# Column maxima and row sums of an attention kernel folded on VectorE by 32x32 block transposes

## What was changed

For groups 0 to 6, the maximum and the sum over the partitions no longer pass through TensorE. VectorE transposes the 128x512 tile in 32x32 blocks, reduces each block's 32 elements, exchanges 64 and then 32 partitions with small copies (128x16 and less), and spreads the result by a block transpose that reads a broadcast. The last group (7) does this for the maximum, and keeps the old way for its sum. The spread maximum lies in SBUF (`mb`), so `subtract_max` now reads two SBUF operands where one was in PSUM. The first `running_sum` step, a copy of tile 0 into PSUM, is gone: the step for tile 1 adds tiles 0 and 1, both in SBUF. Bank 3 becomes the bank of the queries of groups 1 to 7, and the wait of a query for the output of two groups earlier goes away. The orders of all engines are written anew: keys and query of the next group but one are multiplied ahead of the projection of a group, products with the values come later, and weight splits move on GpSimd.

```diff
+    def q_bank(g):
+        return bank(3 if g else 6)
...
-        def row_max(g):
-            dve.wait_ge(mt_mm, g + 1)
-            dve.tensor_reduce(mrow[:, :], bank(B_M).rearrange("p (h n) -> p h n", h=GQ), AX.X, ALU.max)\
-               .then_inc(mr_s, 1)
+        def max_flip(g):
+            dve.wait_ge(mx_s, (KT - 1) * (g + 1))
+            fold_step(dve.transpose(flip[:, :], rmax[:, :]))
+
+        def sum_flip(g):
+            dve.wait_ge(sm_s, (KT - 1) * (g + 1))
+            fold_step(dve.transpose(flip[:, :], csum[:, :]))
+
+        def quadrant(op):
+            folded()
+            fold_step(dve.tensor_reduce(quad[:, :], flip[:, :].rearrange("p (b j) -> p b j", j=BLK), AX.X, op))
+
+        def halves(op):
+            folded()
+            dve.tensor_copy(swap[0:64, :], quad[64:128, :])
+            fold_step(dve.tensor_copy(swap[64:128, :], quad[0:64, :]))
+            folded()
+            fold_step(dve.tensor_tensor(pairs2[:, :], quad[:, :], swap[:, :], op))
+
+        def quarters(op):
+            folded()
+            for at, of in ((0, 32), (32, 0), (64, 96)):
+                dve.tensor_copy(swap[at:at + 32, :], pairs2[of:of + 32, :])
+            fold_step(dve.tensor_copy(swap[96:128, :], pairs2[64:96, :]))
+            folded()
+            fold_step(dve.tensor_tensor(full[:, :], pairs2[:, :], swap[:, :], op))
...
+        def max_spread(g):
+            folded()
+            dve.transpose(mb[:, :].rearrange("p (b j) -> p b j", j=BLK),
+                          full[:, :].unsqueeze(2).to_broadcast([P, NB, BLK])).then_inc(mb_s, 1)
...
+        def inverse_spread(g):
+            folded()
+            dve.transpose(rrow[:, :].rearrange("p (b j) -> p b j", j=BLK),
+                          full[:, :].unsqueeze(2).to_broadcast([P, NB, BLK])).then_inc(inv_s, 1)
 
         def subtract_max(g, b):
...
-            dve.tensor_tensor(part, part, bank(B_M)[0:n, :].unsqueeze(1)
+            dve.tensor_tensor(part, part, mb[0:n, :].unsqueeze(1)
                               .to_broadcast([n, len(STEPS[b]), QW]), ALU.subtract).then_inc(sub_s, 1)
...
-            if kt == 0:
+            so_far = sT[:, 0, :]
+            if kt == 1:
...
-                dve.tensor_copy(sum_bank(g), sT[:, 0, :]).then_inc(sm_s, 1)
-                return
...
-                    if k == 0:
-                        need(pe, o_split, g - 1)
-                product(bank(B_Q), [a[:, k, :] for a in xT], [w[:, k, :] for w in wq],
+                product(q_bank(g), [a[:, k, :] for a in xT], [w[:, k, :] for w in wq],
...
-        def max_transposes(g):
-            pe.wait_ge(mx_s, (KT - 1) * (g + 1))
-            need(pe, sub_s, len(STEPS) * g)
-            transposes([(bank(B_M)[:, h * TOK:(h + 1) * TOK], rmax[:, h * TOK:(h + 1) * TOK])
-                        for h in range(GQ)], mt_mm)
-
-        def max_spread(g):
-            pe.wait_ge(mr_s, g + 1)
-            transposes([(bank(B_M)[:, h * TOK:(h + 1) * TOK], mrow[:, h:h + 1].to_broadcast([P, P]))
-                        for h in range(GQ)], mb_mm)
```

More of the change, by code:

```diff
@@ L387, in _ @@
         x_rstds()
-        for i in range(0, 2):
-            split_wq(1, i)
-        split_wk(1)
         for g in range(KVH - 2):
             if g % 2 == 0:
[L394 to L398, removed]
+                split_wk(g + 1)
+                for i in range(0, 2):
+                    split_wq(g + 1, i)
+                for kt in range(0, 8):
                     p_lo(g, kt)
@@ L401, in _ @@
                     split_wq(g + 2, i)
+                for kt in range(8, 11):
+                    p_lo(g, kt)
                 split_wk(g + 2)
-                split_wv(g // 2 + 1)
-            else:
[L405 to L415, removed]
+                for kt in range(11, 13):
+                    p_lo(g, kt)
+                for i in range(0, 2):
+                    split_wo(g, i)
+                split_wv((g + 1) // 2 + 1)
+                for kt in range(0, 7):
+                    p_lo(g + 1, kt)
+                split_wo(g + 1, 0)
+                for kt in range(7, 9):
+                    p_lo(g + 1, kt)
+                split_wo(g + 1, 1)
+                for kt in range(9, 13):
+                    p_lo(g + 1, kt)
+            else:
+                pass
         g = KVH - 2
+        split_wk(g + 1)
         for i in range(0, 2):
-            split_wo(g, i)
-        for kt in range(0, 13):
+            split_wq(g + 1, i)
+        for kt in range(0, 7):
             p_lo(g, kt)
+        split_wo(g, 0)
+        for kt in range(7, 13):
+            p_lo(g, kt)
+        split_wo(g, 1)
         split_wo(g + 1, 0)
@@ L523, in _ @@
         for i in range(0, 4):
-            ctx_hi(*CTX_UNITS[i])
+            ctx_hi(0, i)
+        for i in range(0, 2):
+            ctx_hi(1, i)
         k_hi(0, 0)
-        for i in range(4, 6):
-            ctx_hi(*CTX_UNITS[i])
+        v_hi(0, 0)
         x_hi()
-        for i in range(0, 4):
-            first_wq_hi(i)
-        ctx_hi(*CTX_UNITS[6])
+        for k in range(0, 2):
+            first_wq_hi(k)
+        ctx_hi(2, 0)
+        for k in range(2, 4):
+            first_wq_hi(k)
@@ L532, in _ @@
+        ctx_hi(2, 1)
+        ctx_hi(3, 0)
+        q_copy(0)
+        tanh_gates()
         k_hi(0, 1)
[L533 to L536, removed]
+        ctx_hi(3, 1)
+        v_hi(0, 1)
         q_hi(0)
[L538 to L546, removed]
+        for kt in range(0, 3):
@@ L547, in _ @@
             evict(0, kt)
         v_hi(0, 2)
-        for kt in range(9, 13):
+        evict(0, 3)
+        for c in range(2, 4):
+            k_hi(0, c)
+        for kt in range(4, 10):
             evict(0, kt)
         v_hi(0, 3)
+        for kt in range(10, 13):
+            evict(0, kt)
+        for c in range(0, 2):
+            k_hi(1, c)
+        exp(0, 0)
+        q_copy(1)
+        exp(0, 1)
+        for kt in range(0, 2):
+            p_hi(0, kt)
+        k_hi(1, 2)
+        exp(0, 2)
@@ L553, in _ @@
+        for kt in range(2, 4):
+            p_hi(0, kt)
+        exp(0, 3)
+        p_hi(0, 4)
+        q_hi(1)
         for g in range(KVH - 2):
             if g % 2 == 0:
[L555 to L558, removed]
+                p_hi(g, 5)
+                k_hi(g + 1, 3)
+                for b in range(4, 6):
                     exp(g, b)
-                for kt in range(0, 2):
+                for kt in range(6, 8):
@@ L561, in _ @@
                     p_hi(g, kt)
[L562 to L568, removed]
-                    evict(g + 1, kt)
[L570 to L575, removed]
+                for kt in range(0, 3):
+                    evict(g + 1, kt)
@@ L576, in _ @@
+                p_hi(g, 8)
+                evict(g + 1, 3)
+                exp(g, 6)
                 v_hi((g + 1) // 2, 4)
-                for kt in range(6, 10):
-                    p_hi(g, kt)
+                for kt in range(4, 6):
+                    evict(g + 1, kt)
                 exp(g, 7)
+                p_hi(g, 9)
+                for u in range(5, 7):
+                    v_hi((g + 1) // 2, u)
+                evict(g + 1, 6)
                 p_hi(g, 10)
-                for kt in range(2, 4):
+                for kt in range(7, 11):
@@ L605, in _ @@
+                q_hi(g + 2)
+                k_hi(g + 2, 1)
+                for b in range(1, 3):
+                    exp(g + 1, b)
+                k_hi(g + 2, 2)
+                exp(g + 1, 3)
+            else:
+                for kt in range(0, 3):
                     p_hi(g, kt)
-                k_hi(g + 1, 3)
                 evict(g + 1, 0)
@@ L609, in _ @@
                 evict(g + 1, 1)
[L610 to L613, removed]
+                p_hi(g, 4)
+                k_hi(g + 1, 3)
+                p_hi(g, 5)
+                for b in range(4, 6):
+                    exp(g, b)
                 p_hi(g, 6)
                 evict(g + 1, 2)
+                for kt in range(7, 9):
+                    p_hi(g, kt)
+                for kt in range(3, 5):
+                    evict(g + 1, kt)
@@ L616, in _ @@
                 v_hi((g + 1) // 2, 0)
-                exp(g, 5)
-                p_hi(g, 7)
                 exp(g, 6)
-                evict(g + 1, 3)
-                p_hi(g, 8)
-                for kt in range(4, 6):
+                evict(g + 1, 5)
+                p_hi(g, 9)
+                evict(g + 1, 6)
+                exp(g, 7)
+                for kt in range(7, 9):
                     evict(g + 1, kt)
-                exp(g, 7)
-                evict(g + 1, 6)
+                p_hi(g, 10)
@@ L661, in _ @@
[L661 to L665, removed]
+                k_hi(g + 2, 0)
+                for b in range(0, 2):
+                    exp(g + 1, b)
+                k_hi(g + 2, 1)
+                o_hi(g)
+                p_hi(g + 1, 0)
+                for b in range(2, 4):
+                    exp(g + 1, b)
+                q_copy(g + 2)
+                k_hi(g + 2, 2)
+                for kt in range(1, 5):
```

(231 more changed lines are left out.)

427 lines of the change are left out of this document (147 added, 280 removed).

## The computation

```python
q = (layernorm(x) @ Wq + bq).reshape(B, L, NKV, G, HDIM)      # NKV = 8, G = 4, HDIM = 128
k, v = split(ctx @ Wkv + bkv)                                 # 1601 keys
scores = einsum('blkgd,bmkd->bkglm', q, k) * scale
attn = softmax(scores, axis=-1)                               # over the 1601 keys
o = einsum('bkglm,bmkd->blkgd', attn, v)
x = x + tanh(g_xattn) * (o @ Wo + bo)
# then x + tanh(g_ffn) * (layernorm(x) @ W_base.T + b_base + lora)
```

## Baseline

| what | value |
|---|---|
| time, median of 3 (lowest to highest) | 414.83 us (414.51 to 415.95) |
| span of the profiled execution, slowest core | 396.2 us (cores 391.6 to 396.2) |
| TensorE (PE) busy | 380.0 us, 96% |
| VectorE (DVE) busy | 287.3 us, 73% |
| GpSimd (POOL) busy | 269.2 us, 68% |
| ScalarE (ACT) busy | 227.7 us, 57% |
| PE transposes of `running_max` and from `row_max` | 32 and 32, mean 276 and 274 ns |
| PE transposes of `column_sum` and from `row_inverse` | 32 and 32, mean 273 and 273 ns |
| `row_max` and `row_sum` reductions on DVE | 8 and 8, mean 692 and 690 ns |
| `pT_lo` on POOL | 104, mean 1300 ns |
| busy from 85 to 130 us | PE 44.52, DVE 34.02, ACT 28.60, POOL 34.19 us |

### Profiler output for the unedited kernel

One profiled execution on the slowest core, in us unless ns is written; L12 is line 12 of the kernel. 1 busy time (PEld: TensorE's weight loads), 2 busy tenths in 40 slices (PEclk: granted clock), 3 DMA queues, 4 the chain that ended last, 5 costly groups with the idle time before them and its releaser, 6 DMA issues.

```text
span 396.2 us, 7418 instructions; the slowest of 8 cores (391.6 to 396.2 us)
## 1 busy us (share of the span) xinstructions
PE 380.0 (96%) x2145; PEld 330.6 (83%) x2145; DVE 287.3 (73%) x427; ACT 227.7 (57%) x384; POOL 269.2 (68%) x206
## 2 busy tenths in 40 slices
PE   7898999999999999999999999999999999989985
PEld 7897889977998889878998889878998889867772
DVE  1578669975697559975797559974897489989553
ACT  3264448853686428853686429852786348959400
POOL 3405616978299947978299957978389959669910
PEclk9999899999999999999999999999999999999999
DMA  7952020012400060012300061013300020250000
GB/s 187 300 199 101 28 108 19 10 55 74 153 12 2 1 213 10 19 53 90 136 18 0 0 214 28 1 55 115 124 2 1 2 106 3 77 218 2 0 2 26
DMA packets 7719, 27.38 MB, mean 69 GB/s; under 512 B 1152, under 2 KB 3200, under 8 KB 5504
## 3 DMA queue, kind: packets, MB, share of 16 engines
q1 hardware_dynamic: 7680, 26.92, 20.4%
HBM read 26.65 MB, written 0.26 MB: 68 GB/s over the span
## 4 chain that ended last, share of the span: by engine, by line
PE 80%; DVE 7%; issue 5%; ACT 3%; DMA 2%; POOL 1%; SPq 1%; DVEq 0%; ACTq 0%; POOLq 0%
PE psum L1096 26%; PE psum L1097 25%; PE psum L1098 25%; PE psum L1145 4%; DMA x_in<-in_x 2%; DVE running_max L762 1%; DVE ctx_lo L722 1%; DVE acc L821 1%; ACT scoresT L477 1%; POOL pT_lo L360 1%; DVE oT_lo L808 1%; ACT ctx_hi L439 1%; ACT pT_hi L508 1%; DVE psum L804 1%; DVE psum L790 0%
## 5 line engine op out<-in xcount | busy, mean ns | idle before, releaser
L360 POOL TENSOR_TENSOR pT_lo<-scoresT,pT_hi 128x512 fp32r<-128x512 f32 (+1 forms) x104 | 132.4, 1300 | 61.0 <-ACT pT_hi L508 60.6
L477 ACT ACTIVATE scoresT<-psum 128x512 f32<-128x512 f32 (+1 forms) x104 | 59.2, 594 | 37.8 <-PE psum L1098 31.9
L762 DVE TENSOR_TENSOR running_max<-psum,running_max 128x512 f32<-128x512 f32 (+1 forms) x88 | 60.5, 688 | 18.0 <-ACT scoresT L477 14.0
L508 ACT ACTIVATE pT_hi<-scoresT 128x512 fp32r<-128x512 f32 (+1 forms) x104 | 62.9, 628 | 17.9 <-PE psum L1098 15.8
L774 DVE TENSOR_TENSOR scoresT<-scoresT,psum 128x1024 f32<-128x1024 f32 (+1 forms) x64 | 63.7, 1012 | 7.2 <-PE psum L1145 7.2
L492 ACT ACTIVATE scoresT<-scoresT 128x1024 f32<-128x1024 f32 (+1 forms) x64 | 57.1, 895 | 16.2 <-DVE scoresT L774 16.0
L790 DVE TENSOR_TENSOR psum<-psum,scoresT 128x512 f32<-128x512 f32 x88 | 61.0, 694 | 3.5
L1096 PE MATMUL psum<-wv_hi,ctx_lo 128*128 128x256 f32 (+1 forms) x208 | 58.2, 280 | 0.0
L1097 PE MATMUL psum<-wv_lo,ctx_hi 128*128 128x256 f32 (+1 forms) x208 | 58.0, 279 | 0.0
L1098 PE MATMUL psum<-wv_hi,ctx_hi 128*128 128x256 f32 (+1 forms) x208 | 58.0, 279 | 0.0
L1096 PE MATMUL psum<-ctx_hi,wk_lo 128*128 128x402 f32 (+1 forms) x128 | 46.3, 362 | 3.9 <-DVE ctx_lo L722 3.9
(11 more groups left out here) (133 smaller groups left out, 716.0 us busy)
## 6 DMA issues: line engine op xcount, KB each, us to landing
wq_raw<-in_Wq SPq DMA_DIRECT2D x8, 1024.0 KB, 5.8
wo_raw<-in_Wo SPq DMA_DIRECT2D x7, 1024.0 KB, 5.9
wk_raw<-in_Wk SPq DMA_DIRECT2D x8, 256.0 KB, 2.6
wv_raw<-in_Wv SPq DMA_DIRECT2D x4, 512.0 KB, 3.7
ctx_raw<-in_ctxT SPq DMA_DIRECT2D x4, 402.0 KB, 11.0
last_wo_raw<-in_Wo SPq DMA_DIRECT2D x1, 1024.0 KB, 6.1
WbT<-in_WbT SPq DMA_DIRECT2D x1, 1024.0 KB, 8.5
ctx_raw<-in_ctxT SPq DMA_DIRECT2D x4, 201.0 KB, 5.3
```

Source lines behind the costliest of these rows:

```text
L360: pool.tensor_tensor(lo[0:n, :], sT[0:n, kt, :], f32(hi[0:n, :]), ALU.subtract)\
L477: act.activation(sT[0:n, kt, :], bank(kt % S_RING)[0:n, :], ACT.Copy).then_inc(s_ev, 1)
L508: act.activation(p_slot(g, kt)[0][0:n, :], sT[0:n, kt, :], ACT.Copy).then_inc(p_hi_s, 1)
L762: dve.tensor_tensor(rmax[0:n, :], bank(kt % S_RING)[0:n, :], so_far, ALU.max).then_inc(mx_s, 1)
```

## On the chip

Change in run time: +10.5%.

| | before | changed |
|---|---|---|
| time, median of 5 runs each | 414.83 us | 457.66 us |
| ratio to before, 95% interval | | 1.1051 (1.1011 to 1.1092) |
| span of the profiled core | 396.2 us | 456.1 us |
| mean granted clock of TensorE on that core | 0.994 | 0.918 |

Each is therefore given as a ratio to the kernel before on its own chip (taken over all their runs, it differs by up to 0.004 from the quotient of the two medians); 0.01 of ratio is about 4 us of the first chip's time. The times in the expectations were worked out against 414.83 us, and are compared as ratios too.

A forecast was written before the change was run, and what follows sets the result against it. TensorE, busy for 96% of the span, was taken as the bound: 10.8 us leave it, about 2 to 3 us are lost to waits and about 1 us won in start-up, giving 406 us from 414.83, range 399 to 417 us.

The forecast's parts named there:

- 30 sets of transposes: On TensorE: sets of four transposes, about 0.36 us each, leave the path that sets the end, 10.8 us in all.
- the small operations: On VectorE, in each fold: about eight small operations at some 0.16 us, within 3.4 us gained per fold.
- VectorE's sum set against TensorE's: VectorE comes to about 287 + 35 + 32 = 354 us in a span of some 388, still under TensorE.
- 0.5 us of waiting for each subtraction: On VectorE: the 64 subtractions of the maximum, both operands in SBUF, wait for GpSimd, 32 us in all.
- The slower case: Subtractions each wait a whole GpSimd operation, 1.3 us; VectorE near 400 us becomes the limit: 422 us; chance of slower 0.18.
- GpSimd's own waits: On GpSimd: the prediction gave no term for it waiting on VectorE, only for VectorE waiting on GpSimd.
- the clock: On TensorE: the prediction gave no term for a change in its granted clock.

## Review

### Why the prediction was wrong

The prediction said 406 us for a kernel that had taken 414.83, and 399 to 417 us as the range; it took 457.66 us, 10.5% more than before.

**The main cause is that VectorE and GpSimd hold each other up in SBUF.** The change gives VectorE two main kinds of operation that wait until a running GpSimd operation ends: the 120 small copies and joins by which the folds exchange partitions, and the 64 subtractions of the maximum, both of whose operands now lie in SBUF. With the same exchange written as reductions of one operand the kernel took 1.029 times as long as before instead of 1.105. So 0.076 of the loss is the waiting of operations of 16 columns; since the two ratios come from different chips (on the second the kernel before took 397.6 us), this is an estimate, and the spans of the profiled cores (456.1, 407.1 and, before, 396.2 us) give 0.124. With GpSimd's low-part subtractions replaced, on top, by memory sets of 1.31 us that read nothing, it took 0.980 times as long as the kernel before: another 0.049 is the mutual waiting of VectorE's operations on two SBUF operands, the subtractions above all, and GpSimd. How the loss divides depends on what else is there: in the kernel before, with its old orders, moving the subtraction's operand to SBUF was enough for 1.110, and the changed kernel with its copies but with the maximum in PSUM was not run.

**The gain was there.** The prediction counted 30 sets of transposes of 0.36 us, 10.8 us in all, as leaving the path, and 406 / 414.83 = 0.979 as the outcome. Once those waits are gone, in the kernel that makes the low parts a constant, the time is 0.980 of the kernel before. TensorE was busy for 368.0 us of 387.6 there, 12.0 us less than before, and its time without work had grown by 3.4 us; that the two ratios agree so closely is partly luck, as other orders and a fuller start-up are in it too (266 matmuls in the first 44 us instead of 234). The new orders and the folds' own work were not the fault. The fold alone is no gain without orders made for it: the kernel before with only its maxima folded on VectorE, free of such waits, took 1.011 times as long.

**The step that failed first: the small operations.** The prediction priced the eight small copies and joins of each fold at 0.16 us each, without a wait. That is their work: in the changed kernel the median copy of 32x16 took 0.169 us. But they averaged 0.51 us, 60.8 us in all for about 19, and single ones took up to 2.34 us, beside GpSimd splits of 2.4 us. The prediction had read a wait of operations with two SBUF operands from the start-up stage of the trace, and applied it to the subtractions only. The Trainium skill's page "SBUF — State Buffer", section "Who interferes with whom", states that a VectorE instruction with two SBUF inputs contends with a GpSimd instruction that reads SBUF, and that copies can enter a mode that takes the ports which both engines share. The trace agrees: a join that began 0.17 us after a GpSimd split took 2.21 us instead of 0.17 and ended 0.04 us after the split, three copies of 32x16 took 3.20 us instead of 0.52 beside a busy GpSimd, and the reductions of one operand that replaced copies and joins took 0.161 to 0.188 us on average in every group.

**The step that failed second: VectorE's sum set against TensorE's.** The prediction allowed 0.5 us of waiting for each subtraction, added it all up to 354 us for VectorE, and took "still under TensorE, but with few gaps" to cost 2 to 3 us. The size of that wait was about right: it was (86.2 - 63.7) / 64 = 0.35 us in the changed kernel, and (103.2 - 63.7) / 64 = 0.62 us in the kernel before with only the subtraction moved to SBUF. What the prediction let it cost was far too little. In this last kernel VectorE was busy 330.9 of 440.8 us, 75%, and the time rose by 11%. The subtraction stands at the head of exponential, high part, low part and product, and behind it on VectorE stand the running maxima that free the score banks, so a wait there reaches TensorE long before VectorE is full: in the changed kernel TensorE waited 17.7 us for running maxima, for 1.2 us before. The slower case that the prediction named, VectorE as the limit because each subtraction waits for 1.3 us, did not come about either: VectorE was busy for 84%.

**Put at nothing: GpSimd's own waits.** The prediction let VectorE wait for GpSimd, but not GpSimd for VectorE. GpSimd's low-part subtraction took 1.51 us instead of 1.30 in the changed kernel, and TensorE waited 13.3 us for the low parts, where it had not waited for them before. With only the subtraction of the maximum moved to SBUF they were TensorE's largest wait, 16.1 us.

**Not in the sum at all: the clock.** The mean granted clock of TensorE went from 0.994 to 0.918 on the profiled cores. It fell after an idle spell, as the timeline shows: after a wait of 4.79 us, 512-column matmuls started 0.43 us apart instead of 0.23 (1.2 instead of 2.4 GHz). The same 2025 matmuls were busy for 396.4 us, and for 376.5 us in the kernel with the exchange as reductions. These 20 us of busy time come with the waits and go with them, and the prediction had no term for them; how much of them lay on the path that sets the end was not measured by itself.

### What to carry to other kernels

When GpSimd reads SBUF for most of the time, price each VectorE operation by where its operands lie before you price it by its columns: keep one operand in PSUM, or write the step as a reduction or block transpose of one SBUF operand. A copy of 16 columns can cost as much as the GpSimd operation that it meets. Judge such waits by what stands behind them in each engine's order, not by whether the engine's busy sum still fits the span.

### What the runs showed of the hardware

- A copy of 32x16 took 0.161 us at least, 0.169 us at the median and 2.343 us at most over 45 of them, its length set by GpSimd and not by its data. A join of 128x16 took 0.174 us at least, 0.176 or 0.177 at the median and up to 2.27 us over 30.
- Moves across partitions (64 to 64 and 32 to 32) written as reductions over one element took 0.156 to 0.167 us, with no outlier among 90, while GpSimd was busy for 72% of the span (63% in the changed kernel). Block transposes of 128x512 took 0.665 to 0.714 us, those with a broadcast source included, over 30 of them in the changed kernel, so they never waited either.
- The waiting goes both ways: GpSimd's subtraction of 128x512 took 1.30 us in the kernel before, 1.51 us in the changed one, and 1.61 us where only the subtraction of the maximum had moved to SBUF.
- GpSimd's memory sets into SBUF hardly held up VectorE's reads of two SBUF operands: 68.2 us for the 64 subtractions, against 63.7 us with the maximum in PSUM and 91.8 us beside the reading GpSimd. The splits of weights on GpSimd still read.
- A third kind of operation came with two SBUF operands: the first step of the running sums, 1.00 us each over eight in the changed kernel, where a copy of 0.69 us had stood.
